# Gated graph network on one core: the aggregate stored as pairs, read and written with a step of two elements

## The chip, the cores and the metric

The kernel runs on one core of a Trainium2 chip. The metric is the device time of one execution in microseconds. The time before the change is the median of three runs.

## What is computed

Sixteen graphs of 512 nodes with 256 features each are normalised, clipped at zero, and put through three steps of a gated graph network; the result is added to the input. Here `adj` is one 512 x 512 matrix, shared by all graphs. All numbers are float32.

```
h = maximum(layernorm(x), 0)
for _ in range(3):
    a  = einsum('nm,bmd->bnd', adj, h)          # in_mat and out_mat are both adj
    av = concatenate([a, a], axis=-1)
    z  = sigmoid(av @ w3.T + b3 + h @ u3.T + c3)
    r  = sigmoid(av @ w4.T + b4 + h @ u3.T + c3)
    hv = tanh(av @ w5.T + b5 + (r * h) @ u5.T + c5)
    h  = (1 - z) * h + z * hv
out = x + h
```

Since both halves of `av` are the same, the kernel adds the two halves of each of w3, w4 and w5 once (`SUMMED`) and multiplies by the sum.

## The kernel before

**Layout.** P = 128 partitions. N = 512 nodes are M = 4 blocks of 128, D = 256 features are C = 2 chunks of 128. The state is kept twice: with nodes on partitions (`hn`, for the aggregation) and with features on partitions (`hf`, for everything else). Each operand of a product is split into a high part of the type float32r and the rest, also float32r (`_hi`, `_lo`), and each product is three passes: high x high, high x low, low x high. `products` (line 349 is its matmul) issues them: one weight load of 128 x 128 and one moving stream of 128 x 512 per pass.

**Units.** Two graphs (`SETS`) are worked on in turn through three steps, which makes six units j = 0 to 5 for a pair of graphs, and there are 8 pairs, so 48 units. TensorE's order within a unit is written out by hand in `slot`:

- `candidate_end` of the unit before: u5 on r*h, 12 products
- `aggregate`: for each chunk c and block m, weights `hn[:, m, c*128:(c+1)*128]`, moving `adjT[:, m, :]`, 24 products; chunk c of the aggregate lies in `agg_z[c]` with features on partitions and nodes along the row
- `hidden_part`: u3 on h, 12 products
- w4, w3 and w5 on the aggregate, 12 products each, with `a_hi[:, c, :]` and `a_lo[:, c, :]` moving and slices of the turned weights `wT` standing

So a unit has 84 products. Between `aggregate` and w4, ScalarE copies the PSUM bank of each chunk to `a_hi` (line 501, the copy helper), and VectorE subtracts `a_hi` from the bank into `a_lo` (line 614, the helper `low`). Before w4, TensorE waits for both chunks of both:

```
pe.wait_ge(a_hi_ready, unit(p, j))
pe.wait_ge(a_lo_ready, unit(p, j))
```

VectorE's queue in a unit, in order: the new state and its transposition in blocks of 32 (lines 708, 711, 717), the low part of the state, `a_lo`, then side work in some units (statistics and normalisation of the next pair's input, lines 623 to 656), rh (line 756), its low part `rh_lo`, the sum for z (762), the low part of the nodes' layout, and keep (776). The first u5 product of the next unit waits for `rh_lo`.

**Start.** 28 warming transposes, then `adj` and the five weight matrices are turned by TensorE (`prepare`, lines 383 and 394) and split by ScalarE and VectorE. The data that is turned is the standing operand of such a transpose, and the identity is the moving one. The adjacency is read with every fourth column:

```
cols = adj_rows[:, :, :].rearrange("q k (p m) -> q k m p", m=M)
last = pe.transpose(dst[:, k * P:(k + 1) * P], cols[:, k, m, :], ident[:, :])
```

The first graph's state is turned at line 362 with columns that are neighbours.

Of the kernel before, what the change touches and what calls it, by code (L numbers as in the profile page):

```python
# [7 lines left out]
F32R = mybir.dt.float32r  # L8
# [3 lines left out]
P = 128  # L12
# [8 lines left out]
def gated_graph_network(nc, x, adj, w3_w, w3_b, u3_w, u3_b, w4_w, w4_b, w5_w, w5_b, u5_w, u5_b, out):  # L21
    B, N, D = x.shape
    M = N // P
    C = D // P
# [3 lines left out]
    with ctx:  # L28
        def sb(name, shape, dt=F32):
            return ctx.enter_context(nc.sbuf_tensor(name, shape, dt))  # L30
# [5 lines left out]
        ident = sb("ident", [P, P])  # L36
# [3 lines left out]
        w_rows = {n: sb(f"{n}_rows", [P, C, 2 * D]) for n in ("w4", "w3", "w5")}  # L40
# [6 lines left out]
        hn_hi = [sb(f"hn_hi{s}", [P, M, D], F32R) for s in range(SETS)]  # L47
        hn_lo = [sb(f"hn_lo{s}", [P, M, D], F32R) for s in range(SETS)]
# [5 lines left out]
        f_blocks = sb("f_blocks", [P, 4, C, M, 32])  # L54
        f_feats = sb("f_feats", [P, 4, C, M, 32])
        h_last = [sb(f"h_last{s}", [P, C, N]) for s in range(SETS)]
        a_hi, a_lo = sb("a_hi", [P, C, N], F32R), sb("a_lo", [P, C, N], F32R)
        u_kept = sb("u_kept", [P, C, N])
        r_buf = sb("r_buf", [P, C, N])
        z_buf = sb("z_buf", [P, C, N])  # L60
# [16 lines left out]
        agg_z = bank[2:4]  # L77
# [49 lines left out]
        SUMMED = ["w4", "w3", "w5"]  # L127
# [10 lines left out]
        def unit(p, j, c=C - 1):  # L138

            return p * (UNITS * C) + (C * j + c + 1)  # L140

        def later(p, j, c=C - 1):

            return p * ((UNITS - SETS) * C) + (C * (j - SETS) + c + 1)
# [9 lines left out]
        def graph(p, s, c=C - 1):  # L154

            return p * (SETS * C) + (C * s + c + 1)
# [9 lines left out]
        def before(p, j):  # L166

            return (p, j - 1) if j else (p - 1, UNITS - 1)
# [175 lines left out]
        def _(pe):  # L344
            def products(dst, terms, start=True, stop=True, onto=False):

                passes = [ab for wh, wl, mh, ml in terms for ab in ((wh, mh), (wh, ml), (wl, mh))]
                for i, (w, m) in enumerate(passes):
                    last = pe.matmul(dst[:, :], w, m, start=start and i == 0, stop=stop and i == len(passes) - 1,  # L349
                                     skip_group_check=onto)  # L350
                return last
# [22 lines left out]
            def prepare(i):  # L374
                name, m = PREP[i]
                dst = bank[PREP_BANK[i]]
                if name == "adj":
                    if m == 0:
                        pe.wait_ge(adj_loaded, 16)

                    cols = adj_rows[:, :, :].rearrange("q k (p m) -> q k m p", m=M)
                    for k in range(M):
                        last = pe.transpose(dst[:, k * P:(k + 1) * P], cols[:, k, m, :], ident[:, :])  # L383
                else:
                    if name in SUMMED:
                        pe.wait_ge(rows_summed, SUMMED.index(name) + 1)
                    else:
                        pe.wait_ge(w_loaded[name], 16)
                    done_with = BANK_FREE[i]
                    pe.wait_ge(prep_hi, done_with)  # L390
                    pe.wait_ge(prep_lo, done_with)
                    for i_c in range(C):
                        for o_c in range(C):
                            last = pe.transpose(dst[:, i_c * D + o_c * P:i_c * D + (o_c + 1) * P],  # L394
                                                w_rows[name][:, o_c, i_c * P:(i_c + 1) * P], ident[:, :])
                last.then_inc(prep_turned, 1)

            def candidate_end(p, j):
# [5 lines left out]
            def aggregate(p, j, first):  # L404
                s = j % SETS
                if first:
                    pe.wait_ge(first_hi, graph(0, 0, 0))
                    pe.wait_ge(first_lo, graph(0, 0, 0))
                elif j < SETS:
                    pe.wait_ge(first_hi, graph(p, s))  # L410
                    pe.wait_ge(first_lo, graph(p, s))
                else:
                    pe.wait_ge(hn_hi_ready, later(p, j))
                    pe.wait_ge(hn_lo_ready, later(p, j))
                if not first:
                    pe.wait_ge(z_summed, unit(*before(p, j)))
                def block(c, m):
                    cols = slice(c * P, (c + 1) * P)
                    return products(agg_z[c], [(hn_hi[s][:, m, cols], hn_lo[s][:, m, cols],
                                                adjT_hi[:, m, :], adjT_lo[:, m, :])],  # L420
                                    start=m == 0, stop=m == M - 1)

                if first:
                    for m in range(M):
                        if m == M // 2:
                            prepare(M)
                            pe.wait_ge(first_hi, graph(0, 0))
                            pe.wait_ge(first_lo, graph(0, 0))
                        pe.wait_ge(prep_hi, m + 1)
                        pe.wait_ge(prep_lo, m + 1)  # L430
                        for c in range(C):
                            done = block(c, m)
                            if m == M - 1:
                                done.then_inc(agg_done, 1)
                    return
                for c in range(C):
                    for m in range(M):
                        done = block(c, m)
                    done.then_inc(agg_done, 1)
# [17 lines left out]
            def slot(p, j, opening, last):  # L457
                first = opening and j == 0
                if not first:
                    candidate_end(*before(p, j))  # L460
                aggregate(p, j, first)
                if first:
                    prepare(M + 1)
                hidden_part(p, j, first)
                if first:
                    prepare(M + 2)
                    prepare(M + 3)
                pe.wait_ge(a_hi_ready, unit(p, j))
                pe.wait_ge(a_lo_ready, unit(p, j))
                for c in range(C):  # L470
                    pe.wait_ge(u_copied, unit(p, j, c))
                    linear("w4", u_r[c], c, a_hi, a_lo, start=False, onto=True).then_inc(r_done, 1)
                if first:
                    prepare(M + 4)
                for c in range(C):
                    linear("w3", agg_z[c], c, a_hi, a_lo).then_inc(z_done, 1)
                if first:
                    pe.wait_ge(prep_hi, len(PREP))
                    pe.wait_ge(prep_lo, len(PREP))
                else:  # L480
                    pe.wait_ge(cand_ready, unit(*before(p, j)))
                for c in range(C):
                    linear("w5", cand_ps[c], c, a_hi, a_lo, stop=False)
# [338 lines left out]
```

## Time and profile before

| | |
|---|---|
| median of 3 runs | 935.64 us (935.5 to 935.68) |
| the profiled execution's own time | 935.58 us |
| its span in the profile | 933.8 us |
| TensorE's granted clock, mean | 0.999 of full speed |
| instructions in the profile | 11967 |
| HBM traffic | 91 GB/s over the span |

The span reaches from the first to the last recorded instruction of the core, and the execution's own time has a little around it. TensorE's matmuls (PE) and its weight loads (PEld) are shown apart and overlap. A matmul's recorded duration includes the time in which its results still drain while the next one streams, so the distance between two starts, not the duration, tells the rate.

### The profile page before, as it was taken

What the parts mean: (1) busy time and instruction counts of PE and PEld (TensorE: products, weight loads), DVE (VectorE), ACT (ScalarE), POOL (GpSimd) and SP (SyncE); (2) the same over time, 40 slices, a digit from 0 to 9 for tenths busy, and PEclk for the clock granted to TensorE, in tenths of its full rate; (3) what the DMA queues carried; (4) which work ended last, traced back from release to release, by engine and by line L of the source; (5) the groups of instructions that cost most, each with busy time, mean ns of one, the idle gap of its engine ahead of it and who ended that gap; (6) DMA issues with size and microseconds to landing.
All of it is one profiled execution on the core that took longest, in us unless ns stands there. A gap on an engine that the chain in (4) does not pass through costs nothing.

```text
span 933.8 us, 11967 instructions
## 1 busy us (share of the span) xinstructions
PE 927.2 (99%) x4112; PEld 768.0 (82%) x4112; DVE 704.6 (75%) x1243; ACT 492.1 (53%) x812; POOL 23.3 (2%) x26
## 2 busy tenths in 40 slices
PE   9999999999999999999999999999999999999997
PEld 8888888888888888888888888888888888888886
DVE  6868877678777787778877688766887579866765
ACT  4655455545655455545554455555554555555543
POOL 2000000000000000000000000000000000000000
PEclk9999999999999999999999999999999999999999
DMA  6221342213322233232232313313233222331112
GB/s 226 91 91 45 117 155 91 90 67 117 130 90 90 80 122 112 90 112 83 97 135 77 123 71 106 133 74 112 90 112 133 71 87 90 135 120 60 46 46 91
DMA packets 55503, 93.55 MB, mean 100 GB/s; under 512 B 7232, under 2 KB 40512, under 8 KB 55360
## 3 DMA queue, kind: packets, MB, share of 16 engines
q1 hardware_dynamic: 55488, 93.35, 27.9%
q8 instruction: 9, 0.15, 0.1%
q14 instruction: 6, 0.05, 0.0%
HBM read 44.05 MB, written 40.89 MB: 91 GB/s over the span
## 4 chain that ended last, share of the span: by engine, by line
PE 99%; DVE 0%; issue 0%; ACT 0%; POOL 0%; POOLq 0%; DVEq 0%
PE bank L349 98%; PE bank L487 1%; PE bank L394 0%; PE bank L383 0%; DVE h_last L695 0%; DVE cand L693 0%; DVE x_out L701 0%; PE bank L362 0%; ACT cand L603 0%; PE bank L370 0%; POOL ident L319 0%; POOL ident L316 0%; POOLq L319 0%; POOL minus_half L317 0%; DVEq L692 0%
## 5 line engine op out<-in xcount | busy, mean ns | idle before, releaser
L756 DVE TENSOR_TENSOR rh<-r_buf,hf 128x512 f32<-128x512 f32 x96 | 65.6, 690 | 133.5 <-ACT r_buf L563 133.5
L349 PE MATMUL bank<-adjT_hi,hn_hi 128*128 128x512 f32 x384 | 149.6, 390 | 0.1
L349 PE MATMUL bank<-adjT_hi,hn_lo 128*128 128x512 f32 x384 | 149.4, 389 | 0.0
L349 PE MATMUL bank<-adjT_lo,hn_hi 128*128 128x512 f32 x384 | 149.4, 389 | 0.0
L588 ACT ACTIVATE cand<-bank,gate_bias 128x512 f32<-128x512 f32 x94 | 64.9, 691 | 100.1 <-PE bank L349 100.0
L501 ACT ACTIVATE a_hi<-bank 128x512 fp32r<-128x512 f32 x96 | 56.8, 593 | 108.3 <-PE bank L349 108.3
L563 ACT ACTIVATE r_buf<-bank,gate_bias 128x512 f32<-128x512 f32 x96 | 66.2, 690 | 68.7 <-PE bank L349 68.7
L614 DVE TENSOR_TENSOR a_lo<-bank,a_hi 128x512 fp32r<-128x512 f32 x96 | 65.3, 682 | 41.6 <-ACT a_hi L501 41.6
L501 ACT ACTIVATE u_kept<-bank 128x512 f32<-128x512 f32 x96 | 57.5, 599 | 72.8 <-PE bank L349 72.8
L349 PEld LDWEIGHTS bank<-adjT_hi,hn_hi 128*128 128x128 f32 x384 | 72.1, 188 | 15.2 <-issue 0.3
L349 PEld LDWEIGHTS bank<-adjT_hi,hn_lo 128*128 128x128 f32 x384 | 72.1, 188 | 15.0
L349 PEld LDWEIGHTS bank<-adjT_lo,hn_hi 128*128 128x128 f32 x384 | 72.1, 188 | 14.9
L708 DVE TENSOR_TENSOR cand<-z_buf,cand 128x512 f32<-128x512 f32 x94 | 62.8, 669 | 27.9 <-ACT cand L588 27.9
L349 PE MATMUL bank<-hf_hi,u3T_hi 128*128 128x512 f32 x192 | 74.9, 390 | 0.2 <-issue 0.2
L349 PE MATMUL bank<-a_hi,w3T_hi 128*128 128x512 f32 x192 | 74.8, 390 | 0.0
L349 PE MATMUL bank<-a_hi,w4T_hi 128*128 128x512 f32 x192 | 74.8, 389 | 0.0
L349 PE MATMUL bank<-hf_lo,u3T_hi 128*128 128x512 f32 x192 | 74.7, 389 | 0.0
L349 PE MATMUL bank<-hf_hi,u3T_lo 128*128 128x512 f32 x192 | 74.7, 389 | 0.0
L349 PE MATMUL bank<-a_hi,w3T_lo 128*128 128x512 f32 x192 | 74.7, 389 | 0.0
L349 PE MATMUL bank<-a_hi,w4T_lo 128*128 128x512 f32 x192 | 74.7, 389 | 0.0
L349 PE MATMUL bank<-a_lo,w4T_hi 128*128 128x512 f32 x192 | 74.7, 389 | 0.0
L349 PE MATMUL bank<-a_lo,w3T_hi 128*128 128x512 f32 x192 | 74.7, 389 | 0.0
(87 smaller groups left out, 1849.8 us busy)
## 6 DMA issues: line engine op xcount, KB each, us to landing
h_bounce<-h_blocks SPq DMA_DIRECT2D x47, 512.0 KB, 2.6
h_nodes<-h_bounce SPq DMA_DIRECT2D x188, 128.0 KB, 2.8
x_in<-in_x SPq DMA_DIRECT2D x16, 512.0 KB, 4.4
x_out<-x_in SPq DMA_DIRECT2D x16, 512.0 KB, 2.9
f_bounce<-f_blocks SPq DMA_DIRECT2D x15, 512.0 KB, 2.6
f_feats<-f_bounce SPq DMA_DIRECT2D x60, 128.0 KB, 2.8
out<-x_out SPq DMA_DIRECT2D x14, 512.0 KB, 2.7
w_rows<-in_L_gnn_w_w SPq DMA_DIRECT2D x3, 512.0 KB, 8.2
```

Of the source, the lines that this page charges most:

```text
L349: last = pe.matmul(dst[:, :], w, m, start=start and i == 0, stop=stop and i == len(passes) - 1, skip_group_check=onto)
L487: pe.transpose(turned[0][:, 0:P], ident[:, :], ident[:, :])
L501: return act.activation(dst, src, ACT.Copy)
L563: act.activation(r_buf[:, c, :], u_r[c][:, :], ACT.Sigmoid, bias=gate_bias[:, 0, c:c + 1]).then_inc(r_ready, 1)
L588: act.activation(cand[:, c, :], cand_ps[c][:, :], ACT.Tanh, bias=gate_bias[:, 2, c:c + 1]).then_inc(cand_ready, 1)
L614: return dve.tensor_tensor(dst, src, f32(hi), ALU.subtract)
L708: dve.tensor_tensor(cand[:, c, :], z_buf[:, c, :], cand[:, c, :], ALU.mult).then_inc(zc_ready, 1)
L756: dve.tensor_tensor(rh[:, c, :], r_buf[:, c, :], hf[s][:, c, :], ALU.mult).then_inc(rh_ready, 1)
```

## The change

The weights of an aggregation product are no longer 128 neighbouring columns of the state but every second one: chunk 0 is the even features, chunk 1 the odd ones. The aggregate is stored as [P, N, C], so that the two chunks' values of one node lie side by side; `a_hi` and `a_lo` are views of it, in which consecutive nodes are two elements (8 bytes) apart. ScalarE and VectorE write these views and TensorE streams them. So that w4, w3 and w5 meet the aggregate in the same order of features, their transposes take every second column too. The other operands are as they were.

```
-        a_hi, a_lo = sb("a_hi", [P, C, N], F32R), sb("a_lo", [P, C, N], F32R)
+        a_hi_pairs, a_lo_pairs = sb("a_hi", [P, N, C], F32R), sb("a_lo", [P, N, C], F32R)
+        a_hi = a_hi_pairs[:, :, :].rearrange("p n c -> p c n")
+        a_lo = a_lo_pairs[:, :, :].rearrange("p n c -> p c n")
...
-                            last = pe.transpose(dst[:, i_c * D + o_c * P:i_c * D + (o_c + 1) * P],
-                                                w_rows[name][:, o_c, i_c * P:(i_c + 1) * P], ident[:, :])
+                            if name in SUMMED:
+
+                                part = w_rows[name][:, o_c, 0:D].rearrange("p (k c) -> p c k", c=C)[:, i_c, :]
+                            else:
+                                part = w_rows[name][:, o_c, i_c * P:(i_c + 1) * P]
+                            last = pe.transpose(dst[:, i_c * D + o_c * P:i_c * D + (o_c + 1) * P], part, ident[:, :])
...
+                def every_other(hn, m, c):
+
+                    return hn[s][:, m, :].rearrange("p (k c) -> p c k", c=C)[:, c, :]
+
                 def block(c, m):
-                    cols = slice(c * P, (c + 1) * P)
-                    return products(agg_z[c], [(hn_hi[s][:, m, cols], hn_lo[s][:, m, cols],
+                    return products(agg_z[c], [(every_other(hn_hi, m, c), every_other(hn_lo, m, c),
                                                 adjT_hi[:, m, :], adjT_lo[:, m, :])],
                                     start=m == 0, stop=m == M - 1)
```

## Rows read from the trace of the kernel before

**Rows 1.** The page: busy time by engine, and the chain's shares by line.

```profile
PE 927.2 (99%) x4112; PEld 768.0 (82%) x4112; DVE 704.6 (75%) x1243; ACT 492.1 (53%) x812; POOL 23.3 (2%) x26
...
PE bank L349 98%; PE bank L487 1%; PE bank L394 0%; PE bank L383 0%; DVE h_last L695 0%; DVE cand L693 0%; DVE x_out L701 0%; PE bank L362 0%; ACT cand L603 0%; PE bank L370 0%; POOL ident L319 0%; POOL ident L316 0%; POOLq L319 0%; POOL minus_half L317 0%; DVEq L692 0%
```

**Rows 2.** The chain in order of time: start us, us, what.

```profile
13.40 0.44 PE bank L394 x4
...
16.61 0.44 PE bank L394 x4
...
37.72 888.37 PE bank L349 x3918
926.09 0.02 issue
926.11 0.70 ACT cand L603
```

**Rows 3.** Groups by form: busy us, mean ns of one, idle before them.

```profile
L349 PE MATMUL bank<-adjT_hi,hn_hi 128*128 128x512 f32 x384 | 149.6, 390 | 0.1
...
L349 PE MATMUL bank<-a_hi,w4T_hi 128*128 128x512 f32 x192 | 74.8, 389 | 0.0
...
L349 PEld LDWEIGHTS bank<-adjT_hi,hn_hi 128*128 128x128 f32 x384 | 72.1, 188 | 15.2 <-issue 0.3
...
L614 DVE TENSOR_TENSOR a_lo<-bank,a_hi 128x512 fp32r<-128x512 f32 x96 | 65.3, 682 | 41.6 <-ACT a_hi L501 41.6
...
L501 ACT ACTIVATE a_hi<-bank 128x512 fp32r<-128x512 f32 x96 | 56.8, 593 | 108.3 <-PE bank L349 108.3
```

**Rows 4.** Weight loads and transposes of lines 383 and 362, in order of time.

```profile
7.23 2.00 PEld L383 LDWEIGHTS bank<-ident,adj_rows 128*128 128x128 f32 x16
7.34 2.09 PE L383 MATMUL bank<-ident,adj_rows 128*128 128x128 f32 x16
9.26 1.04 PE L362 MATMUL bank<-ident,h_first 128*128 128x128 f32 x8
...
L383 PEld LDWEIGHTS bank<-ident,adj_rows x16: 197/209/213, 7.2 to 9.0; 128*128 128x128 f32 x16
L383 PE MATMUL bank<-ident,adj_rows x16: 283/283/286, 7.3 to 9.1; 128*128 128x128 f32 x16
...
L362 PEld LDWEIGHTS bank<-ident,h_first x8: 139/140/152, 9.1 to 9.9; 128*128 128x128 f32 x8
L362 PE MATMUL bank<-ident,h_first x8: 272/272/273, 9.3 to 10.0; 128*128 128x128 f32 x8
```

**Rows 5.** Timeline, 513 to 517 us: start us, us, engine, line, operation [idle before].

```profile
513.25 0.68 DVE L614 TENSOR_TENSOR a_lo<-bank,a_hi 128x512 fp32r<-128x512 f32 x1
513.61 0.39 PE L349 MATMUL bank<-adjT_hi,hn_lo 128*128 128x512 f32 x1
...
514.03 0.60 ACT L501 ACTIVATE a_hi<-bank 128x512 fp32r<-128x512 f32 x1 [1.46 <-PE bank L349]
514.66 0.69 DVE L614 TENSOR_TENSOR a_lo<-bank,a_hi 128x512 fp32r<-128x512 f32 x1 [0.72 <-ACT a_hi L501]
...
516.33 0.39 PE L349 MATMUL bank<-hf_hi,u3T_lo 128*128 128x512 f32 x1
516.33 0.19 PEld L349 LDWEIGHTS bank<-a_hi,w4T_hi 128*128 128x128 f32 x1
```

**Rows 6.** Timeline of VectorE in a unit j = 4, and TensorE's u5 load.

```profile
552.74 0.69 DVE L614 TENSOR_TENSOR a_lo<-bank,a_hi 128x512 fp32r<-128x512 f32 x1 [0.72 <-ACT a_hi L501]
...
559.25 1.29 DVE L614 TENSOR_TENSOR rh_lo<-rh,rh_hi 128x512 fp32r<-128x512 f32 x2
...
562.57 0.19 PEld L349 LDWEIGHTS bank<-rh_hi,u5T_hi 128*128 128x128 f32 x1
```

**Rows 7.** VectorE's busy time by stretches of 19 us, from j = 4 on.

```profile
547.00:566.00 19.00, 17.86 (x38) 1.00 0.31 110
566.00:585.00 19.00, 15.41 (x27) 1.00 0.36 128
...
604.00:623.00 19.00, 12.78 (x21) 1.00 0.24 91
```

## The prediction

> **What bounds the kernel now.** I read the page first, then the chain in order of time, then the groups by form, then one unit of work instruction by instruction, and last the one place of the trace where an operand is read with a step. The page says that TensorE is busy for 927.2 of 933.8 us and that 98% of the chain that ended last is line 349, the product helper [rows 1]. The chain in order of time shows that this is one piece: from 37.72 us on, 3918 products follow one another for 888.37 us without a link of any other engine, and the end is a few us of evacuation [rows 2]. So the time of the kernel is a count of products times the distance between two of them, and that distance is 888.37 / 3918 = 226.7 ns. At the granted clock of full speed (2.4 GHz) 512 columns are 213.3 ns of it, so 13.4 ns come on top. A recorded duration of 390 ns is not the price of a product: it overlaps the next one, which starts 0.23 us later.
>
> The groups give the counts [rows 3]: three groups of 384 aggregation products (adjacency moves, the normalised state is the weights), and fifteen groups of 192, nine of which move a_hi or a_lo. With two chunks of features, 48 units (8 pairs of graphs x 6) and 84 products a unit, one unit takes 84 x 226.7 = 19.04 us. VectorE is busy 704.6 us and ScalarE 492.1 us; both wait for TensorE, and nothing of theirs is on the path after the start.
>
> **The change part by part.** It adds and removes no instruction, transfer or wait. It changes the step of operands in four places.
>
> *1. Moving operands a_hi and a_lo.* 9 x 192 = 1728 products now stream 512 elements with a step of 8 bytes. The lower bound is no cost: nothing is moved less, so I exclude a gain. No row shows a moving operand with a step. The nearest is the transpose of the adjacency, whose weight load takes every fourth column of fp32, a step of 16 bytes. Its loads last 209 ns, against 140 ns for the next eight, whose columns are neighbours [rows 4]. The distance is the better measure: the 16 stepped transposes span 2.09 us with the last one's own 0.283, so (2.09 - 0.283) / 15 = 120.5 ns each; the 8 plain ones (1.04 - 0.272) / 7 = 109.7 ns. A step of 16 bytes thus costs some 11 ns per 128 columns. That is evidence that reading with a step is not free at 16 bytes, and it sets the upper bound here. Suppose that the price goes by the stretch of memory crossed: 128 x 16 = 2048 bytes took at most 120.5 ns. A moving operand of 512 elements at 8 bytes crosses 4096 bytes, which is 241 ns by that rate. Against 226.7 ns this is +14 ns, and if the 13.4 ns stay on top, +27.5 ns. Over 1728 products that is 24 to 48 us (an estimate). A harsher bound is that a stepped stream runs at half rate: 1728 x 213.3 = 369 us.
>
> I take nothing. The slowed case crosses 16 bytes an element; at 8 bytes two elements still share each 16 bytes, and what the 16-byte step lost was only a tenth of the distance.
>
> The Trainium skill bears on this (SBUF — State Buffer, in the section on door 1, the DMA port swizzle): SBUF is read in lines of 16 bytes, and full rate needs at least two hits in each line, so a step of 8 bytes in fp32 is still free and one of 16 is not. The trace agrees as far as it goes, with 209 against 140 ns for 16 bytes; no row tests 8. By that rule the sum is +0, by the row's rate it is up to +48 us.
>
> *2. Weights of the aggregation.* 3 x 384 = 1152 loads now take every second fp32 column. A load in this stream lasts 188 ns and starts with the product ahead of it [rows 3, 5], so it has 226.7 - 188 = 39 ns to spare. By the same rate 128 columns at 8 bytes cross 1024 bytes, 60 ns, less than the 109.7 ns that plain loads are apart, so the value that I take is 0. The bounds: nothing, and the whole price of the 16-byte row. Added to the distance that is 1152 x 10.8 ns = 12 us; if 69 ns more made a load outlast the product (188 + 69 = 257, 30 ns over), 1152 x 30 = 35 us. Against the latter, the 209 ns loads ran 120 ns apart [rows 4], so a load longer than the distance does not set it.
>
> *3. Transposes of w4, w3 and w5.* 12 weight loads take every second column, and they lie on the path before 37.7 us (line 394, 0.44 us for each four) [rows 2]. They cost 0, or 12 x 10.8 ns = 0.13 us by the 16-byte row, or 12 x 69 ns = 0.8 us if the longer load is paid in full. I take 0.05 us.
>
> *4. Evacuations.* 96 copies by ScalarE write a_hi with a step of 8 bytes (593 ns now), and 96 subtractions by VectorE read a_hi and write a_lo with it (682 ns) [rows 3]. Queued behind them: on TensorE, all of w4's products of the unit, which wait for both; on ScalarE the copy u_kept; on VectorE the next unit of side work and then rh.
> The tightest place is the second chunk. After the aggregate's last product a_hi runs from 514.03 to 514.63, a_lo from 514.66 to 515.35, and w4's first weight load starts at 516.33 [rows 5]. Twelve u3 products cover it, and 0.98 us is left over. The first chunk's a_lo has 0.70 us before it would delay the second's (513.93 to 514.63) [rows 5]. So both operations together may grow from 1.29 to 2.27 us, 1.76 times, before TensorE waits.
>
> Behind that, the fullest stretch is unit j = 4, where VectorE works without a gap from a_lo at 552.74 to rh_lo, done at 560.54; the first u5 load wants that at 562.57 [rows 6], 2.0 us later. The unit is 17.86 of 19 us busy, the next 15.41 and the others down to 12.78 [rows 7], so a delay is caught up in the next. An a_lo slower by as much as half costs 0.34 us a piece and stays under both covers. Cost: 0. No row has an element-wise operation with a step, so its price is open between nothing and, as for the others, a doubling. A doubling of both gives 1.29 - 0.98 = 0.31 us of stall a unit, 48 x 0.31 = 15 us.
>
> Here the Trainium skill speaks against the change (Vector Engine (DVE) Microarchitecture Reference, section 5.2): VectorE keeps its full rate only where elements come in runs of two adjacent words, and it gives 1.98 ns a column with all three operands hopping and 2.5 ns with one stepping by 24 words. An estimate from it is 512 x 2.5 + 75 = 1.36 us for a_lo, +0.67 us. That alone would still be inside the 0.98 us; ScalarE would have to add over 0.3 us.
>
> **The sum.** 0 + 0 + 0.05 + 0 on the profiled execution's own 935.58 us (span 933.8 us, and 1.8 us around it) is 935.6 us. The median of the three runs is 935.64, the same within 0.1, so I predict 935.7 us.
>
> **The rivals.**
> - *Forecast: all steps of two read at full rate, the evacuations stay covered.* 935.7 us, its own range 935.2 to 936.8. What speaks for it is that the 16-byte step, twice as far, costs only a tenth of the distance. Chance 0.69.
> - *The moving step costs by the bytes crossed.* +14 to +27.5 ns on each of 1728 products, 960 to 983 us. For it: that rate is the only one a stepped read shows in this trace. Against it: at 16 bytes nothing is shared between elements, at 8 it is. Chance 0.12. That the stream halves (935.7 + 369 = 1305 us) has 0.05.
> - *The weights' step costs.* +10.8 to +30 ns on 1152 loads, 948 to 970 us. Against it stand the 39 ns of cover and the overlap of loads. Chance 0.05.
> - *VectorE and ScalarE become slow enough to stall TensorE.* It decides once a_hi plus a_lo take over 2.27 us; at twice their time 951 us. For it: VectorE's operation has the step on two of three operands. Against it: 0.98 us of cover. The skill's rule above lies behind this one. Chance 0.06.
> - *Faster.* Nothing is removed, and TensorE has no idle time to give back. Only the 13.4 ns over the bare 213.3 could shrink, if a stepped read met the weight load differently; at 1 ns a product on the 1728 that is 934.0 us. Nothing in a row speaks for it. Chance 0.03.
>
> That the change does nothing is the forecast itself.
>
> **How the numbers follow.** A measurement of this kernel tells about 0.2% (1.9 us) from no change. The forecast lies inside it: same 0.69. The faster case gives 0.03, and all others, 0.12 + 0.05 + 0.05 + 0.06 = 0.28, are slower. The range is set from 934.5 us to 961 us: it takes in the forecast, the stall of the evacuations at 951, the low parts of the two slower TensorE cases, and leaves out the rest of these and the half rate, about 0.15 in all.
>
> **What would show it.** In the profile after, 3918 products from about 37.7 us on should again take 888 us, 226.7 ns each; the groups that move a_hi should stay at 389 to 390 ns and the loads hn_hi and hn_lo at 188 ns. The transposes of line 394 should show loads between 140 and 209 ns. a_lo of VectorE may grow; if it does, its wait for a_hi shrinks and no wait of TensorE for it appears. If the products that move a_hi or a_lo are over 10 ns further apart than those that move hf, step 1 is wrong. If those of the aggregation alone are, step 2. If TensorE is idle before w4's first product of each unit, step 4. The first of these is what would most likely make the prediction wrong.

## The result and the profile after

The kernel after takes 1335.26 us (median of 4 runs, 1335.12 to 1335.43), against 935.57 us for the kernel before in the same comparison: 1.4273 times as long, with a 95% interval of 1.4256 to 1.4289. That is 399.7 us more, far above the range. Its profiled execution has a span of 1333.6 us at a granted clock of 0.999, so the clock is not the cause.

The head of the page, beside [rows 1]:

```profile
PE 1326.8 (99%) x4112; PEld 807.9 (61%) x4112; DVE 713.4 (53%) x1243; ACT 499.2 (37%) x812; POOL 20.7 (2%) x26
```

TensorE has as many instructions and is as full as before. It does not wait; its products take longer. The chain in order of time (start us, us, what), beside [rows 2]; it now counts its last piece from an earlier product:

```profile
26.62 1299.08 PE bank L351 x3978
1325.70 0.02 issue
1325.72 0.70 ACT cand L612
```

The groups by form (busy us, mean ns of one, idle before), beside [rows 3]. Lines 349, 501 and 614 are now 351, 510 and 623:

```profile
L351 PE MATMUL bank<-adjT_hi,hn_hi 128*128 128x512 f32 x384 | 151.5, 395 | 0.3 <-DVE adjT_lo L623 0.3
...
L351 PE MATMUL bank<-a_hi,w4T_hi 128*128 128x512 f32 x192 | 120.3, 627 | 0.0
L351 PE MATMUL bank<-rh_hi,u5T_hi 128*128 128x512 f32 x192 | 75.9, 395 | 0.0
L351 PE MATMUL bank<-hf_hi,u3T_hi 128*128 128x512 f32 x192 | 75.0, 390 | 0.0
...
L351 PEld LDWEIGHTS bank<-adjT_hi,hn_hi 128*128 128x128 f32 x384 | 74.2, 193 | 15.9 <-issue 0.6
...
L623 DVE TENSOR_TENSOR a_lo<-bank,a_hi 128x512 fp32r<-128x512 f32 x96 | 65.6, 685 | 59.6 <-ACT a_hi L510 59.6
...
L510 ACT ACTIVATE a_hi<-bank 128x512 fp32r<-128x512 f32 x96 | 59.9, 625 | 114.5 <-PE bank L351 114.5
```

The group that moves a_hi goes from 389 to 627 ns. The aggregation, whose weights are stepped, goes from 390 to 395, and its weight loads from 188 to 193. VectorE's a_lo is the same, ScalarE's a_hi 32 ns longer.

Durations overlap, so the sum is made from starts. The timeline of one unit of the kernel after, at the first product of each part:

```profile
705.47 0.61 PE L351 MATMUL bank<-a_hi,w4T_hi 128*128 128x512 f32 x1
...
721.76 0.41 PE L351 MATMUL bank<-rh_hi,u5T_hi 128*128 128x512 f32 x1
...
724.52 0.39 PE L351 MATMUL bank<-adjT_hi,hn_hi 128*128 128x512 f32 x1
...
730.12 0.39 PE L351 MATMUL bank<-hf_hi,u3T_hi 128*128 128x512 f32 x1
...
732.85 0.61 PE L351 MATMUL bank<-a_hi,w4T_hi 128*128 128x512 f32 x1
```

| part of a unit | products | before, at 226.7 ns | after | more, in 48 units |
|---|---|---|---|---|
| w4, w3, w5 (moving stepped) | 36 | 8.16 us | 16.29 us, 452.5 ns each | 390 us |
| u5 | 12 | 2.72 | 2.76 | 2 |
| aggregation (weights stepped) | 24 | 5.44 | 5.60, 233.3 ns each | 8 |
| u3 | 12 | 2.72 | 2.73 | 0.5 |

The sum is some 400 us, the measured difference 399.7. The moving step doubles the distance of its products: from the starts they are 453.3 ns apart, and only the first after u3 is nearer, at some 432 ns. By the prediction's own sign (over 10 ns further apart than the products that move hf) step 1 is wrong.

### The profile page after: what moved, and what is told of

Same layout as the page of the kernel before. It is cut to its first block, busy times and chain, and to the rows that moved or that the text cites. A ratio compares the mean times of both kernels' runs of the same rounds, so it can differ in the third digit from the quotient of the medians.

```text
span 1333.6 us, 11967 instructions
## 1 busy us (share of the span) xinstructions
PE 1326.8 (99%) x4112; PEld 807.9 (61%) x4112; DVE 713.4 (53%) x1243; ACT 499.2 (37%) x812; POOL 20.7 (2%) x26
## 4 chain that ended last, share of the span: by engine, by line
PE 99%; DVE 1%; DMA 0%; ACT 0%; POOL 0%; issue 0%; DVEq 0%; POOLq 0%
PE bank L351 98%; DMA x_in<-in_x 0%; PE bank L401 0%; DVE h_last L704 0%; DVE stats L632 0%; DVE cand L702 0%; DVE x_out L710 0%; POOL rstd L327 0%; DVE h_first L646 0%; PE bank L372 0%; ACT cand L612 0%; DVE hn_lo L627 0%; ACT hn_hi L513 0%; DVE adjT_lo L623 0%; DVE mean_var L637 0%
## 5 line engine op out<-in xcount | busy, mean ns | idle before, releaser
L351 PE MATMUL bank<-a_hi,w3T_hi 128*128 128x512 f32 x192 | 121.4, 632 | 0.0
L351 PE MATMUL bank<-a_lo,w3T_hi 128*128 128x512 f32 x192 | 121.3, 632 | 0.0
L351 PE MATMUL bank<-a_hi,w3T_lo 128*128 128x512 f32 x192 | 121.3, 632 | 0.0
L351 PE MATMUL bank<-a_hi,w4T_lo 128*128 128x512 f32 x192 | 121.3, 632 | 0.0
L351 PE MATMUL bank<-a_hi,w5T_hi 128*128 128x512 f32 x192 | 121.3, 632 | 0.0
L351 PE MATMUL bank<-a_lo,w5T_hi 128*128 128x512 f32 x192 | 121.3, 632 | 0.0
L351 PE MATMUL bank<-a_hi,w5T_lo 128*128 128x512 f32 x192 | 121.3, 632 | 0.0
L351 PE MATMUL bank<-a_lo,w4T_hi 128*128 128x512 f32 x192 | 121.2, 631 | 0.0
L771 DVE TENSOR_TENSOR z_buf<-bank,u_kept 128x512 f32<-128x512 f32 x96 | 66.4, 692 | 95.9 <-PE bank L351 95.9
L589 ACT ACTIVATE z_buf<-z_buf,gate_bias 128x512 f32<-128x512 f32 x96 | 69.3, 722 | 98.3 <-DVE z_buf L771 98.3
```

The source lines that it names most:

```text
L589: act.activation(z_buf[:, c, :], z_buf[:, c, :], ACT.Sigmoid, bias=gate_bias[:, 1, c:c + 1]).then_inc(z_ready, 1)
L771: dve.tensor_tensor(z_buf[:, c, :], agg_z[c][:, :], u_kept[:, c, :], ALU.add).then_inc(z_summed, 1)
```

## The experiments

On the chips of these runs the kernel before took 935.5 to 935.6 us. A price per product is (time - 935.6) / 1728, on top of 226.7 ns, unless said otherwise; it puts all that a layout costs on the 1728 products that move a_hi or a_lo. Each edit is shown by the lines that matter; the views of a_hi and a_lo and the lines that copy and subtract follow from them.

**Each step by itself.** The weights' step alone, an edit of the kernel after:

```
-        a_hi_pairs, a_lo_pairs = sb("a_hi", [P, N, C], F32R), sb("a_lo", [P, N, C], F32R)
...
+        a_hi, a_lo = sb("a_hi", [P, C, N], F32R), sb("a_lo", [P, C, N], F32R)
```

> The weights' step alone: aggregation and the transposes of w4, w3 and w5 take every second column, while a_hi and a_lo lie in rows as before and are streamed and written with neighbouring elements. Computes the reference. Theory A (each step has its own price, read from the groups of the profile after): only the 1152 aggregation products get further apart, by 233.5 - 226.7 = 6.8 ns, so 935.6 + 7.8 = 943.4 us; products that move a_hi or a_lo return to 389 ns and 226.7 ns apart. Rival B (the slow products come from weights and moving operand both being stepped in neighbouring products, or from the order of features): a large part of the 400 us stays. Rival C: the 6.8 ns of the aggregation are an echo of the slow stream and vanish, 935.6 us.

Measured: 943.31 us, 1.0083 times the kernel before (1.0066 to 1.0100). Theory A holds: +7.8 us over 1152 products is 6.8 ns each, and the products that move a_hi are back at 390 ns of duration.

The moving step alone, in the kernel before, as all edits that follow but that of the weights' larger step:

```
-        a_hi, a_lo = sb("a_hi", [P, C, N], F32R), sb("a_lo", [P, C, N], F32R)
+        a_hi_pairs, a_lo_pairs = sb("a_hi", [P, N, C], F32R), sb("a_lo", [P, N, C], F32R)
+        a_hi = a_hi_pairs[:, :, :].rearrange("p n c -> p c n")
+        a_lo = a_lo_pairs[:, :, :].rearrange("p n c -> p c n")
```

> The moving step alone: a_hi and a_lo are stored as pairs, the weights of all products and transposes are neighbouring columns as before. Computes the reference. Theory A: 1728 products at 453.3 ns instead of 226.7 ns, 935.6 + 1728 x 0.2266 = 1327.2 us, aggregation back at 226.7 ns. Rival B (both steps are needed): clearly under 1327 us. ScalarE's write of a_hi should stay near 625 ns and VectorE's a_lo near 685 ns.

Measured: 1327.1 us, 1.4185 times (1.4157 to 1.4214). Theory A again, to 0.1 us. The two parts add up: 391.5 + 7.8 = 399.3 of 399.7 us.

One of three products stepped:

```
+        a_hi, a_lo_pairs = sb("a_hi", [P, C, N], F32R), sb("a_lo", [P, N, C], F32R)
+        a_lo = a_lo_pairs[:, :, :].rearrange("p n c -> p c n")
```

> Only a_lo is stored as pairs, a_hi in rows as before, weights of neighbouring columns: one product of three moves a stepped operand. Computes the reference. Theory A (each product pays for its own moving operand alone): 576 x 0.2266 = 130.5 us, 1066.1 us. Rival K (the stepped stream also slows the weight load or the product behind it): more, since each slow product now has two others between it and the next; a slowing of 6 ns in each product behind a stepped one would give 3.5 us on top, 1069.6 us. Rival of the writes (ScalarE's and VectorE's stepped accesses slow TensorE): a third of 391 us does not hold, since ScalarE writes no step here.

Measured: 1073.59 us, 1.1475 times (1.1452 to 1.1498), +138.0 us. Rival K is right beside A: 7.5 us more than 576 doublings. The groups show where (the kernel with a_lo alone stepped):

```profile
L350 PE MATMUL bank<-a_lo,w4T_hi 128*128 128x512 f32 x192 | 118.0, 615 | 0.0
L350 PE MATMUL bank<-a_hi,w4T_lo 128*128 128x512 f32 x192 | 79.5, 414 | 0.0
L350 PE MATMUL bank<-a_hi,w4T_hi 128*128 128x512 f32 x192 | 75.5, 393 | 0.0
```

The product behind a stepped one is 25 ns longer although its own operand has no step, and the one after that 4 ns. Most of that is moved and not added, as the starts show (the same kernel):

```profile
613.21 0.61 PE L350 MATMUL bank<-a_lo,w4T_hi 128*128 128x512 f32 x1
613.65 0.41 PE L350 MATMUL bank<-a_hi,w4T_lo 128*128 128x512 f32 x1
613.90 0.40 PE L350 MATMUL bank<-a_hi,w4T_hi 128*128 128x512 f32 x1
614.14 0.61 PE L350 MATMUL bank<-a_lo,w4T_hi 128*128 128x512 f32 x1
```

Over all units the stepped product is 436 ns from the next one, 17 less than the 453 of a stepped product among its like; the next takes some 252 and the third 232. Together the three take 240 ns more than three plain ones, of which 226.6 are the doubling and 13 the change between the two kinds.

The writes are not the cause. ScalarE writes no step here, and the stepped product is slow all the same. VectorE does write one, but TensorE waits for a_lo_ready before w4, so its writes are done before the slow products begin.

**What a slow moving operand is: the distance.** A step of four elements, with two of four left empty:

```
+        a_hi_pairs, a_lo_pairs = sb("a_hi", [P, N, 4], F32R), sb("a_lo", [P, N, 4], F32R)
```

> As the run with the moving step alone, but a_hi and a_lo are stored in rows of four, two of which are left empty, so that the moving operand has a step of four elements, 16 bytes. Computes the reference. Theory P (two adjacent fp32 words are read together, and any step loses one of the two): 453 ns a product as with a step of two, 1327 us. Rival L (the price goes by the memory crossed, as the prediction's upper bound had it, now with the measured rate): twice as much crossed, 906 ns a product, 935.6 + 1728 x 0.68 = 2110 us. Rival M (lines of 16 bytes, each of which needs two hits): a step of 16 bytes has one hit a line, so it is slower than the step of 8 bytes, somewhere between 453 and 906 ns.

Measured: 1341.67 us, 1.4341 times (1.4312 to 1.4370), 461.7 ns a product. Rival L, the idea behind the prediction's upper bound, falls: twice the memory crossed costs 8 ns a product more, not 453. A price for each 16 bytes touched falls with it, since a product touches 512 such pieces here and 256 at a step of two. P and M are both close, neither exact. This run shows more on the two other engines (groups of the kernel with a moving step of four):

```profile
L503 ACT ACTIVATE a_hi<-bank 128x512 fp32r<-128x512 f32 x96 | 103.8, 1084 | 85.3 <-PE bank L351 85.3
L616 DVE TENSOR_TENSOR a_lo<-bank,a_hi 128x512 fp32r<-128x512 f32 x96 | 102.8, 1073 | 54.4 <-ACT a_hi L503 54.4
```

At 16 bytes both grow by over a half. Together they take 2.16 us, under the 2.27 us of the prediction's step 4, and no wait of TensorE for a_lo appears.

A step of three:

```
+        a_hi_pairs, a_lo_pairs = sb("a_hi", [P, N, 3], F32R), sb("a_lo", [P, N, 3], F32R)
```

> float32r, a_hi and a_lo stored in rows of three, one left empty: a moving step of 12 bytes, so that one or two elements lie in each 16 bytes. Computes the reference. Theory N: between the 453 ns of two and the 461 ns of one, 1327 to 1342 us. Rival L (memory crossed): 680 ns, 1719 us.

Measured: 1324.51 us, 1.4156 times (1.4128 to 1.4185), 451.8 ns a product. That is 2.6 us under the step of two, just below the interval of theory N (it says that the number of the stream's elements in each 16 bytes decides, and its main test comes below, with bfloat16), and far from rival L. Copy and subtraction took 854 and 842 ns, between those of 8 and of 16 bytes.

**The length of the runs.** The same interleaving, but in runs of neighbours. Runs of two:

```
+        a_hi_pairs, a_lo_pairs = sb("a_hi", [P, N // 2, C, 2], F32R), sb("a_lo", [P, N // 2, C, 2], F32R)
+        a_hi = a_hi_pairs[:, :, :, :].rearrange("p n c t -> p c n t")
...
+            return bank[:, :].rearrange("p (n t) -> p n t", t=2)
```

> The same interleaving of the two chunks, but in runs of two: a_hi and a_lo are stored as [nodes / 2][chunk][2], so the moving operand reads two adjacent words that begin at a multiple of 8 bytes, and then skips two. The weights are neighbouring columns. It crosses as much memory as the step of two. Computes the reference. Theory P: full rate, 226.7 ns a product, 935.6 us. Rival L (memory crossed): 453 ns, 1327 us. Rival S (any moving pattern that is not one run is slow, whatever it skips): 453 ns or more, at least 1327 us.

Measured: 1327.24 us, 1.4187 times (1.4163 to 1.4210). Theory P falls: two neighbours on an 8-byte boundary are as slow as none. Theory S stands; rival L gives the same number here, but has fallen with the step of four.

Runs of four:

```
+        a_hi_pairs, a_lo_pairs = sb("a_hi", [P, N // 4, C, 4], F32R), sb("a_lo", [P, N // 4, C, 4], F32R)
```

> The two chunks interleaved in runs of four nodes: a_hi and a_lo are stored as [nodes / 4][chunk][4], so the moving operand reads 16 adjacent bytes that begin at a multiple of 16, and skips 16. Weights are neighbouring columns. Computes the reference. Theory Q (a full 16 bytes is what TensorE has to get from neighbours, and two words were too few): 226.7 ns a product, 935.6 us. Theory D (a moving pattern with a gap anywhere is read at half rate, whatever the length of its runs): 453 ns, 1327 us. Theory G (each gap costs a little time): 127 gaps in place of 255, so the extra 226 ns halve, 340 ns a product, 1131 us.

Measured: 946.24 us, 1.0113 times (1.0093 to 1.0133), 232.9 ns a product. The cliff lies between two and four neighbours. The same group in the two kernels, runs of two first:

```profile
L354 PE MATMUL bank<-a_hi,w4T_hi 128*128 128x512 f32 x192 | 120.4, 627 | 0.0
```

```profile
L354 PE MATMUL bank<-a_hi,w4T_hi 128*128 128x512 f32 x192 | 75.8, 395 | 0.0
```

D and S fall, and G too; Q holds but for 6.2 ns.

Runs of eight:

```
+        a_hi_pairs, a_lo_pairs = sb("a_hi", [P, N // 8, C, 8], F32R), sb("a_lo", [P, N // 8, C, 8], F32R)
```

> float32r, a_hi and a_lo stored as [nodes / 8][chunk][8]: runs of 32 bytes, 63 gaps in place of 127. Computes the reference. If the 10.7 us of runs of four are a price per gap (6.2 ns / 127 = 0.05 ns): half of it, 941 us. If runs of four only just miss the rate because each 16 bytes is followed by a skip: nothing is left with 32, 935.6 us.

Measured: 947.13 us, 1.0123 times (1.0103 to 1.0143), 6.7 ns a product more. Neither expectation holds: half the gaps cost no less. What the 6 to 7 ns are stays open.

Runs of 256:

```
+        a_hi_pairs, a_lo_pairs = sb("a_hi", [P, N // 256, C, 256], F32R), sb("a_lo", [P, N // 256, C, 256], F32R)
```

> The two chunks interleaved in halves: a_hi and a_lo are stored as [2][chunk][256], so the moving operand is two runs of 256 elements with one gap of 1 KB. Computes the reference. Theory Q: 226.7 ns, 935.6 us. Theory D: 453 ns, 1327 us, since there is one gap. Theory G: one gap costs 0.9 ns, 937 us.

Measured: 935.58 us, 1.0000 times (0.9990 to 1.0010). One gap costs nothing.

**The start address.** No gap, but an odd word to begin with:

```
+        a_hi_odd, a_lo_odd = sb("a_hi", [P, C, N + 2], F32R), sb("a_lo", [P, C, N + 2], F32R)
+        a_hi, a_lo = a_hi_odd[:, :, 1:N + 1], a_lo_odd[:, :, 1:N + 1]
```

> No step and no gap: a_hi and a_lo are rows of 512 neighbouring nodes, but each begins one fp32 word after a multiple of 8 bytes. Computes the reference. Theory Q or P (TensorE reads neighbours together in aligned groups): each group now lies across two, which costs between one more read in a product (228 ns, 938 us) and the full doubling (453 ns, 1327 us). Theory D (only gaps matter): 226.7 ns, 935.6 us.

Measured: 947.73 us, 1.0128 times (1.0111 to 1.0145), 7.0 ns a product. Between the two ends of Q or P and much nearer the low one: a shifted row is not halved, but it isn't free either.

**Bytes or elements.** The aggregate and the turned w4, w3 and w5 as bfloat16:

```
+        kind = {n: BF if n in ("w4", "w3", "w5") else F32R for n in w_rows}
...
+        a_hi_pairs, a_lo_pairs = sb("a_hi", [P, N, 2], BF), sb("a_lo", [P, N, 2], BF)
```

> a_hi, a_lo and the turned w4, w3 and w5 are bfloat16 in place of float32r, and a_hi and a_lo are stored as pairs: the moving operand has a step of two elements as in the change, but of 4 bytes. It leaves out precision (the low parts are rounded to bfloat16). Theory B (bytes count: 4 bytes apart as before the change): 226.7 ns a product or less, at most 936 us. Theory E (any step of two elements halves the stream, whatever the type): 453 ns, about 1327 us.

Measured: 936.68 us, 1.0011 times (1.0001 to 1.0022), 0.7 us above theory B's bound and far from E. A step of two elements is not slow as such.

bfloat16 with a step of four, two elements of each row left empty:

```
+        a_hi_pairs, a_lo_pairs = sb("a_hi", [P, N, 4], BF), sb("a_lo", [P, N, 4], BF)
```

> As the bfloat16 run with a step of two, but a_hi and a_lo are stored in rows of four elements, two of them left empty: a step of four bfloat16 elements, 8 bytes, the distance at which float32r was halved. It leaves out precision (low parts rounded to bfloat16). Theory N (what counts is how many of the stream's elements lie in each 16 bytes: four give full rate, two half): two lie in each 16 bytes, 453 ns a product, about 1327 us. Rival T (the halving belongs to the 4-byte type): 226.7 ns, 936 to 937 us.

Measured: 1343.84 us, 1.4363 times (1.4335 to 1.4392). Its time lies above 1327, and the excess has another cause. The groups and the waits (engine line waited for: us in total, times, longest us) of this kernel:

```profile
L505 ACT ACTIVATE a_hi<-bank 128x512 bf16<-128x512 f32 x96 | 127.2, 1328 | 73.9 <-PE bank L353 73.9
L618 DVE TENSOR_TENSOR a_lo<-bank,a_hi 128x512 bf16<-128x512 f32 x96 | 126.0, 1317 | 52.1 <-ACT a_hi L505 51.9
...
L353 PE MATMUL bank<-a_lo,w4T_hi 128*128 128x512 bf16 x192 | 121.2, 631 | 0.0
```

```profile
PE bank L353 <- DVE a_lo L618: 10.6, 43, 0.8
```

The product lasts 631 ns as with float32r at 8 bytes, and by the starts these products are 452 ns apart, so theory N holds and rival T falls. Copy and subtraction together take 2.65 us, over the 2.27 us that step 4 had worked out, and TensorE waits for a_lo before w4: the stall of the rival, in a kernel where it does decide. The rivals' sum gives (2.65 - 2.27) x 48 = 18 us for that stall. The starts show it whole, here in one unit:

```profile
600.08 0.39 PE L353 MATMUL bank<-hf_hi,u3T_lo 128*128 128x512 f32 x1
600.70 0.61 PE L353 MATMUL bank<-a_hi,w4T_hi 128*128 128x512 bf16 x1 [0.23 <-DVE a_lo L618]
```

From the last u3 product to the first of w4 this kernel takes 641 ns on average, the kernel with the moving step of two 243 ns: (641 - 243) x 48 = 19 us. The slow products, 452.1 in place of 453.3 ns apart, give 2 us back, and the 17 us left are the 408.2 - 391.5 = 16.7 us by which the time lies over that of the step of two. The 10.6 us of the wait are less, because the profile counts it only from the end of the last product's recorded duration.

bfloat16 with neighbours:

```
+        a_hi, a_lo = sb("a_hi", [P, C, N], BF), sb("a_lo", [P, C, N], BF)
```

> The control of the bfloat16 runs: the same types, a_hi and a_lo in rows of neighbouring nodes. It leaves out precision (low parts rounded to bfloat16). If the 1.1 us by which the run with a step of two lay over the kernel before belongs to the types, this takes 936.7 us too; if it belongs to the step, 935.6 us.

Measured: 920.06 us, 0.9835 times (0.9819 to 0.9852). A surprise: neither 936.7 nor 935.6. The types alone save 15.5 us, and the step of two costs them again, 16.6 us. bfloat16 with neighbours has its products 215.8 ns apart (from the starts of the timeline), with a step of two 226. The weights are bfloat16 in both, and their loads last 97 and 96 ns, so the difference belongs to the moving operand.

bfloat16 in runs of two:

```
+        a_hi_pairs, a_lo_pairs = sb("a_hi", [P, N // 2, C, 2], BF), sb("a_lo", [P, N // 2, C, 2], BF)
+        a_hi = a_hi_pairs[:, :, :, :].rearrange("p n c t -> p c n t")
```

> Types as in the bfloat16 runs (precision of the low parts is left out), a_hi and a_lo stored as [nodes / 2][chunk][2]: runs of two elements, 4 bytes, with a gap of 4 bytes, so four elements of the stream in each 16 bytes. Theory N (number of elements per 16 bytes; four are enough): 226.7 ns, 936.7 us as with a step of two. Rival R (what is needed is a run of at least four neighbours, and bfloat16's step of two was let through for another reason): 453 ns, 1327 us.

Measured: 936.51 us, 1.0010 times (1.0000 to 1.0020). Theory N: four elements in 16 bytes are enough, as runs of two or as single ones. Rival R falls.

**The weights' step, larger**, an edit of the kernel with the weights' step alone. It leaves out the right pairing of nodes and features.

```
+                    half = hn[s][:, parts_of_bank(m // 2), :].rearrange("p m d -> p (m d)")
+                    return half.rearrange("p (k f) -> p f k", f=4)[:, 2 * c + m % 2, :]
```

> The weights alone, as in the run with only their step, but the aggregation takes every fourth column of 512, a step of 16 bytes in place of 8. It mixes two blocks of nodes in each load and so leaves out the right pairing of nodes and features in the aggregate; all instructions keep their number and shapes. Theory F (any step costs a weight load the same, as the fp32 transposes do: 208 ns at 8 bytes, 209 ns at 16): 233.5 ns a product, 943.4 us. Rival L (memory crossed): twice the extra, 240 ns, 951 us.

Measured: 945.98 us, 1.0111 times (1.0094 to 1.0128), 9.0 ns a product: between F and L. The loads in this kernel:

```profile
L349 PEld LDWEIGHTS bank<-adjT_hi,hn_hi 128*128 128x128 f32 x384 | 118.8, 309 | 2.4 <-issue 0.5
```

They last 309 ns, longer than the distance of 235.7 ns, and the distance grows by 9 ns alone: the load does not set it.

**A version that beats both.** All high and low parts as bfloat16, with neighbours everywhere:

```
-F32R = mybir.dt.float32r
+F32R = mybir.dt.bfloat16
...
-                return ap.bitcast(F32)
+                return ap if ap.dtype == mybir.dt.bfloat16 else ap.bitcast(F32)
```

> All high and low parts (adjacency, state, aggregate, weights, r*h) are bfloat16, all in rows of neighbours as in the kernel before. It leaves out precision: high plus low carry fewer bits than with float32r. With bfloat16 on the aggregate alone its products were 215.7 ns apart in place of 226.7. Theory Y (each product of neighbours in bfloat16 runs at 215.7 ns): 935.6 - 4032 x 0.0110 = 891 us. Rival Z (the gain is bound to changes of type or to these products, or VectorE or ScalarE now come late, with 18.1 us a unit): 905 us or more.

Measured: 892.60 us, 0.9541 times the kernel before (0.9525 to 0.9557). Theory Y, within 2 us. The chain of this kernel:

```profile
37.24 845.81 PE bank L349 x3918
```

845.81 / 3918 = 215.9 ns for every product, 10.8 ns less than in [rows 2]. It gives up precision for it; how much was not measured.

**Taken together**, the prices of a moving operand of 512 elements:

| elements of the stream in each 16 bytes | cases | ns a product |
|---|---|---|
| 8 | bfloat16, neighbours | 216 |
| 4 | float32r neighbours; runs of 256; bfloat16 step of two, runs of two | 226 to 227 |
| 4, in lines with gaps between them or across a boundary | float32r runs of four and eight, odd start | 233 to 234 |
| 2 | float32r step of two, runs of two; bfloat16 step of four | 452 to 453 |
| 1 to 2 | float32r step of three | 452 |
| 1 | float32r step of four | 462 |

Those of bfloat16 are from the starts, the others from the times. Theory N sorts all of these layouts rightly into fast and slow. Three elements in each 16 bytes were not run, and no run shows what in the chip is behind it.

## Why the prediction was wrong

**What failed is step 1**, "I take nothing" for the moving operands. The doubling stood in it as a bound (369 us) and among the rivals as 1305 us with a chance of 0.05; it happened, at 391.5 us. The size differs since what doubles is the whole distance of 226.7 ns, not the bare 213.3 ns of its columns.

Two pieces of reasoning led to it.

The row of the 16-byte step was read as a rate. The transposes were 109.7 and 120.5 ns apart [rows 4], and I divided bytes by that distance. But a distance shows a slower read only as far as nothing covers it, and those loads, of 209 ns each, overlapped. The duration in the same rows, 140 against 209 ns, was the sign of a read that is much slower. The kernel after gives the point that was missing. Its transposes of w4, w3 and w5, with a step of 8 bytes, beside those of u3 and u5 without one:

```profile
L401 PEld LDWEIGHTS bank<-ident,w_rows x12: 194/208/209, 16.2 to 20.4; 128*128 128x128 f32 x12
...
L401 PEld LDWEIGHTS bank<-ident,u_rows x8: 138/140/161, 12.9 to 26.2; 128*128 128x128 f32 x8
```

A load with 8 bytes takes 208 ns, one with 16 took 209 ns [rows 4]. So for these transposes the price does not go by the memory crossed, and the row of the 16-byte step was already the price of a step of 8. (For the weight loads of the aggregation that is not so: 188, 193 and 309 ns without a step, at 8 and at 16 bytes.) The columns of the moving operand are 213.3 of the 226.7 ns of distance, so a slower read of them has next to nothing to hide behind.

The second was the argument that "two elements still share each 16 bytes". The runs show that four elements in each 16 bytes are enough, that two are not, and that two are about as bad as one. Here the trace disagrees with the page: the Trainium skill (SBUF — State Buffer, the section on door 1) has two hits in a line suffice, and two hits took 453 ns in place of 226.7, with one hit at 462. The measurement decides. On VectorE and ScalarE that rule fits the float32r layouts (685 and 625 ns at 8 bytes, 1073 and 1084 at 16), and not bfloat16 with a step of four, where two hits took 1317 and 1328 ns.

**Step 2** failed as well, by little: "the value that I take is 0" missed 7.8 us. Its reason, 39 ns of cover, does not account for what happened. The loads grew by 5 ns only, to 193, and stayed 34 ns short of the distance, yet the distance grew by 6.8; with loads of 309 ns, which no cover could hold, it grew by 9.0. So what these products pay does not go by how long the load lasts, and what it does go by stays open. The lower of the step's two slow bounds, 12 us, was above the price. That an outlasting load doesn't set the distance was right (309 ns of load at 235.7 ns).

**Step 3**: the 12 loads last 208 ns, as the upper bound had it. They start 120 ns apart in place of 109, as the 16-byte row had it, which makes 0.1 us in all.

**Step 4 held.** a_lo went from 682 to 685 ns, a_hi from 593 to 625. In the timeline of the kernel after the second chunk ends long before w4's load:

```profile
702.94 0.62 ACT L510 ACTIVATE a_hi<-bank 128x512 fp32r<-128x512 f32 x1 [1.58 <-PE bank L351]
...
703.60 0.69 DVE L623 TENSOR_TENSOR a_lo<-bank,a_hi 128x512 fp32r<-128x512 f32 x1 [0.91 <-ACT a_hi L510]
...
705.24 0.19 PEld L351 LDWEIGHTS bank<-a_hi,w4T_hi 128*128 128x128 f32 x1
```

That is 0.95 us to spare, where [rows 5] have 0.98. The point of 2.27 us from which TensorE waits was confirmed from both sides: no wait for a_lo at 2.16 us, one at 2.65 us. The rule of the Trainium skill on VectorE that was cited there (Vector Engine (DVE) Microarchitecture Reference, section 5.2, full rate only for runs of two adjacent words) did not show at a step of two words: 685 ns with two of three operands stepped.

Of the sum, then, the first term carried nearly everything: 0 in place of 391.5 us, beside 0 in place of 7.8 us in the second. The chance of the half rate was set low by one row that measured something that was covered.

## What to carry to other kernels

Where the distance between products is the time of the kernel, the moving operand has next to no cover, and its layout comes first: its step cost 391.5 us here, that of the weights 7.8. Keep at least four of its elements in each 16 bytes, which for float32r is 16 neighbouring bytes (runs of four cost 1% of the kernel's time, runs of two 42%). In the kernels tried, such runs begin at a multiple of their own length; whether that matters is not shown. If two tensors have to be interleaved, do it in long runs; runs of 256 were free. And when a price is taken from a row, ask first what was covering it there: use the duration of an operation beside the distance, and move the price to the new place only if the cover comes along. The weights' step warns of the other side: a duration that stays inside its cover is no proof that the distance stays.

## What the runs showed that was not expected

- Of the 13.4 ns above the bare 213.3 ns of each product, 10.8 go with the layout of the moving operand: with eight bfloat16 elements in each 16 bytes the distance is 215.9 ns, and the whole kernel takes 892.6 us in place of 935.6. bfloat16 read with a step of two, four in each 16 bytes, has the distance of float32r again, 226 ns.
- A product behind a slow one is 25 ns slower with no step of its own, while the slow one is 17 ns nearer to it than to one of its like.
- A row that begins on an odd word costs 7.0 ns a product, as do runs of four or eight. That all three are about alike suggests one cause, which no run here isolates.
- ScalarE's and VectorE's stepped accesses by distance, in float32r: 8 bytes 626 and 683 ns, 12 bytes 854 and 842 ns, 16 bytes 1084 and 1073 ns. In bfloat16 at 8 bytes, a step of four elements, they took 1328 and 1317 ns, so for them it is not the distance alone.
